# Step sizes of a state-space scan by one softplus function, with `du` written two steps sooner

**Trace summary.** One profiled execution on the slowest core, in us unless ns is written; L12 is line 12 of the kernel. 1 busy time (PEld: TensorE's weight loads), 2 busy tenths in 40 slices (PEclk: granted clock), 3 DMA queues, 4 the chain that ended last, 5 costly groups with the idle time before them and its releaser, 6 DMA issues.

```text
span 507.3 us, 4398 instructions; the slowest of 8 cores (499.9 to 507.3 us)
## 1 busy us (share of the span) xinstructions
PE 388.9 (77%) x1429; PEld 183.8 (36%) x1429; DVE 384.5 (76%) x448; ACT 221.0 (44%) x300; POOL 159.2 (31%) x104
## 2 busy tenths in 40 slices
PE   1528999996887899697689784668254888778897
PEld 1104455323375335392133221212112543333654
DVE  3767747779577305547996999989999999994692
ACT  3466735885422428346437492655232422110100
POOL 0210001122000000061441663645224558691380
PEclk9999959999699798756669955868555899999999
DMA  7760600031000003782166694683455685100510
GB/s 156 167 155 1 143 14 0 2 85 27 1 1 1 1 0 95 172 203 49 29 156 164 134 239 114 176 206 85 114 122 148 184 207 133 33 0 1 156 59 32
DMA packets 17169, 47.77 MB, mean 94 GB/s; under 512 B 4749, under 2 KB 6443, under 8 KB 16927
## 3 DMA queue, kind: packets, MB, share of 16 engines
q1 hardware_dynamic: 17147, 47.49, 38.1%
HBM read 31.69 MB, written 2.62 MB: 68 GB/s over the span
## 4 chain that ended last, share of the span: by engine, by line
DVE 25%; PE 21%; issue 7%; DMA 7%; POOL 3%; SPq 2%; ACT 1%; POOLq 0%; DVEq 0%; ACTq 0%
DVE delta_rows L2009 9%; DMA late<-du_scratch 6%; PE spare L1608 5%; DVE late L1361 4%; PE ysum L1739 3%; PE ysum L173 2%; PE spare L1739 2%; DVE late L1419 2%; PE ysum L1597 2%; DVE late L2009 2%; POOL late L1403 2%; DVE early L2034 1%; PE delta_rows L1760 1%; PE delta_rows L151 1%; PE ysum L183 1%
## 5 line engine op out<-in xcount | busy, mean ns | idle before, releaser
L1403 POOL TENSOR_TENSOR late<-late,early 128x1024 f32<-128x1024 f32 x45 | 93.5, 2089 | 156.1 <-PE ysum L1597 75.4
L2009 DVE TENSOR_TENSOR_SCAN delta_rows<-delta_rows,late 128x1024 f32<-128x1024 f32 x42 | 96.0, 2286 | 15.2 <-POOL late L1403 8.0
L1894 ACT ACTIVATE delta_rows<-delta_rows,w_nega 128x1024 f32<-128x1024 f32 x48 | 52.2, 1088 | 111.2 <-PE delta_rows L1760 111.1
L1760 PE MATMUL delta_rows<-dstk,w_sel 96*128 96x512 f32 x96 | 47.3, 582 | 51.3 <-DVE late L1419 42.2
L1419 DVE TENSOR_TENSOR late<-delta_rows,early 128x1024 f32<-128x1024 f32 x42 | 51.3, 1221 | 1.2
L1760 PEld LDWEIGHTS delta_rows<-dstk,w_sel 96*128 96x128 f32 x96 | 19.4, 244 | 85.9 <-DVE late L1419 50.1
L1597 PE MATMUL ysum<-late,w_ysel 128*32 128x512 f32 x192 | 43.0, 806 | 0.7 <-DVE late L1419 0.7
L1739 PE MATMUL spare<-late,w_wconv 128*128 128x384 f32 x80 | 28.8, 497 | 4.0 <-DVE late L1361 4.0
L1608 PE MATMUL spare<-early,w_wconv 96*96 96x512 f32 x64 | 31.5, 646 | 0.0
L936 PE MATMUL h<-early,late 128*96 128x512 f32 x48 | 27.4, 653 | 4.5 <-DVE late L598 4.5
L610 DVE SCALAR_TENSOR_TENSOR early<-early,late,h 96x512 f32<-96x512 f32 x24 | 17.7, 738 | 13.4 <-ACT early L825 13.0
(11 more groups left out here) (256 smaller groups left out, 704.5 us busy)
## 6 DMA issues: line engine op xcount, KB each, us to landing
late<-du_scratch SPq DMA_DIRECT2D x48, 512.0 KB, 5.8
dstk<-early SPq DMA_DIRECT2D x16, 192.0 KB, 3.9
early<-late SPq DMA_DIRECT2D x21, 128.0 KB, 2.4
late<-late SPq DMA_DIRECT2D x4, 567.0 KB
early<-bc_scratch SPq DMA_DIRECT2D x4, 512.0 KB, 7.4
late<-late SPq DMA_DIRECT2D x4, 504.0 KB, 5.4
du_scratch<-early SPq DMA_DIRECT2D x4, 384.0 KB, 3.3
late<-late SPq DMA_DIRECT2D x2, 697.5 KB, 6.9
```

What stands on the lines that cost most here:

```text
L1403: engine.tensor_tensor(hs[q % 6][:], du[q % 3][:], bst[par][:], ALU.mult).then_inc(s_dbu[k].sem, 1)
L1760: mm = nc.tensor.matmul(pd[q % 2][:, half(h)], sel, dstk[j][:, half(h)], start=True, stop=True)
L1894: nc.scalar.activation(pd[q % 2][:], pd[q % 2][:], ACT.Exp, scale=env["nega"][:, c * NG + g:c * NG + g + 1]).then_inc(s_da.sem, 1)
L2009: nc.vector.tensor_tensor_scan(state(img, q)[:], pd[q % 2][:], hs[q % 6][:], 0.0, ALU.mult, ALU.add).then_inc(s_h.sem, 1)
```

**Timings so far.**

| what | value |
|---|---|
| time, median of 3 (lowest to highest) | 511.61 us (510.11 to 515.22) |
| the profiled execution: its time, and its span on the slowest core | 509.33 us, 507.3 us |
| spans of the 8 cores | 499.9 to 507.3 us |
| busy: TensorE, VectorE, ScalarE, GpSimd | 77%, 76%, 44%, 31% |
| chain that ended last, by engine | VectorE 25%, TensorE 21%, issue 7%, DMA 7%, GpSimd 3%, ScalarE 1% |

**Task.**

```python
# layer 1, set-up of its weights
m = jax.nn.softplus(mats[i])
# layer 3, per image: L = 1024 pixels in sequence, D_INNER = 192 channels, 16 states each
x_conv = silu(xc)
dt, B_ssm, C_ssm = jnp.split(x_dbl, [DT_RANK, DT_RANK + D_STATE], axis=-1)
dt_lin = dt @ W_dt.T + b_dt
delta = jax.nn.softplus(dt_lin + b_dt)
def step(h, inp):
    u_t, d_t, B_t, C_t = inp
    dA = jnp.exp(d_t[..., None] * A)
    h = dA * h + (d_t * u_t)[..., None] * B_t[:, None, :]
    y_t = jnp.einsum('bdn,bn->bd', h, C_t)
    return (h, y_t)
```

**Change tried.**

`log(1 + exp(-|z|))` with a correction of the rounding, plus `max(z, 0)`, is replaced by ScalarE's `Softplus`, both in the set-up and for the step sizes. For the step sizes it is taken twice straight from PSUM, once into `sl` as float32 and once into `sw` rounded to the high part; VectorE keeps the product with `u` and the subtraction that gives the low part. `du` is written at step 3 instead of 5 and 17 instead of 19, and the stacks at steps 5 and 19 instead of 7 and 21. In the first turn the product and the low part now come after four of the eight products of spectra instead of after six.

```diff
 # set-up, VectorE
-            ch.link(nc.vector.scalar_tensor_tensor(out=sp_t[:, 0, :], in0=pm[:], scalar=-1.0, in1=pm[:], op0=ALU.mult, op1=ALU.max))
             v.wait_ge(act, 1)
-            ... four more VectorE instructions on sp_t, the last of which writes msp
 # set-up, ScalarE
-            nc.scalar.activation(sp_t[:, 1, :], sp_t[:, 0, :], ACT.Exp, scale=-1.0).then_inc(act, 1)
-            nc.scalar.activation(sp_t[:, 3, :], sp_t[:, 1, :], ACT.Ln, bias=1.0).then_inc(act, 1)
             a.wait_ge(loaded, n_loads)
+            nc.scalar.activation(msp[:], pm[:], ACT.Softplus).then_inc(act, 1)
             nc.scalar.activation(tf[:], pf[:], ACT.Tanh).then_inc(act, 1)
 # queue of DMAs
+                    if scan and q == 3:
+                        write_du(b, par, 1)
                     if scan and q == 5:
-                        write_du(b, par, 1)
-                    if scan and q == 7:
                         stacks(b, 1)
...
+                        if q == 17:
+                            write_du(b + 1, 1 - par, 0)
                         if q == 19:
-                            write_du(b + 1, 1 - par, 0)
-                        if q == 21:
                             stacks(b + 1, 0)
 # ScalarE
-                def absolute(f, c):        # Abs and Relu, each for two halves, from PSUM
-                def exponential(f, c):     # Exp, then Identity with bias 1
-                def logarithm(f, c):       # Ln
-                def upper(f, c):           # copy rounded to the high part
+                def step_sizes(f, c):
                     for j in range(2):
                         wait(a, s_stk[j], f, c * 16 * 2)
+                    wait(a, s_delta, f, c)
+                    bias = env["bdt2"][:, c:c + 1]
                     for h in range(2):
                         wait_full(a, use, f"step{c}", h)
+                        nc.scalar.activation(sl[:, half(h)].bitcast(F32), use.bank(f"step{c}", h)[0:DC, :], ACT.Softplus, bias=bias).then_inc(s_step.sem, 1)
+                    for h in range(2):
+                        was_read(nc.scalar.activation(sw[:, half(h)], use.bank(f"step{c}", h)[0:DC, :], ACT.Softplus, bias=bias), f"step{c}", h)
...
-   chunk 1: absolute q 0, exponential q 1, logarithm q 3, upper q 6
+   chunk 1: step_sizes q 0
-   chunk 0 of the next image: absolute q 15, exponential q 16, logarithm q 17, upper q 20
+   chunk 0 of the next image: step_sizes q 15
 # VectorE
-                def rounding(fc, f, c):    # sv = (sv - 1) - sw
-                def log1p(fc):             # sl = (sl - ln_one) - sv
-                def step_sizes(fc):        # sl = sr + sl
-                def step_times_u(fc, uf, c):
+                def step_times_u(f, c, uf):
+                    wait(v, s_step, f, 2 * c + 2)
+                    wait(v, s_duw, f, c * 16)
                     nc.vector.tensor_tensor(sv[:], sl[:].bitcast(F32), uf[c][:], ALU.mult).then_inc(s_delta.sem, 1)
-                def lower(f, c):
-                    wait(v, s_hi, f, c + 1)
+                def lower(f, c, use):
+                    for h in range(2):
+                        wait_read(v, use, f"step{c}", h)
                     nc.vector.tensor_tensor(sl[:], sl[:].bitcast(F32), sw[:].bitcast(F32), ALU.subtract).then_inc(s_lo.sem, 1)
...
-   chunk 1: rounding q 4, log1p q 4, step_sizes q 5, step_times_u q 5, lower q 7
+   chunk 1: step_times_u q 2, lower q 3
-   chunk 0 of the next image: rounding q 18, log1p q 18, step_sizes q 19, step_times_u q 19, lower q 21
+   chunk 0 of the next image: step_times_u q 16, lower q 17
```

More of the change, by code:

```diff
@@ L225, in setup @@
         mask = sb("mask", [128, 32])
-        sp_t = sb("sp_t", [128, 4, 36])
         msp = sb("msp", [128, 36])
@@ L244, in _ @@
             v.wait_ge(loaded, n_loads)
-            ch.link(nc.vector.scalar_tensor_tensor(out=sp_t[:, 0, :], in0=pm[:], scalar=-1.0, in1=pm[:], op0=ALU.mult, op1=ALU.max))
-            marks["abs"] = ch.n
             v.wait_ge(act, 1)
[L249 to L254, removed]
             nc.vector.tensor_copy(env["m0"][:], msp[0:C, 0:3])
@@ L282, in _ @@
             blocks(env["w2"][r].rearrange("p s (o c) -> p (s o) c", c=32), r, lin[r, 0, :], 9)
-            v.wait_ge(act, 3)
+            v.wait_ge(act, 2)
             ch.link(nc.vector.tensor_tensor(env["w2"][0:C], w2u[:], tf[:, 0:3].unsqueeze(2).broadcast_to([C, G3, C]), ALU.mult))
@@ L295, in _ @@
         def _(a):
-            a.wait_ge(dve, marks["abs"])
-            nc.scalar.activation(sp_t[:, 1, :], sp_t[:, 0, :], ACT.Exp, scale=-1.0).then_inc(act, 1)
-            a.wait_ge(act, 1)
-            nc.scalar.activation(sp_t[:, 3, :], sp_t[:, 1, :], ACT.Ln, bias=1.0).then_inc(act, 1)
             a.wait_ge(loaded, n_loads)
+            nc.scalar.activation(msp[:], pm[:], ACT.Softplus).then_inc(act, 1)
             nc.scalar.activation(tf[:], pf[:], ACT.Tanh).then_inc(act, 1)
@@ L1195, in stage_c @@
         sw, sl = (early.take([DC, L]).bitcast(F32R) for n in range(2))
-        sv, sr = (early.take([DC, L]) for n in range(2))
+        sv = early.take([DC, L])
         dstk = [ctx.enter_context(nc.sbuf_tensor(f"dstk{j}", [DC, L], F32R)) for j in range(4)]
-        ones, ln_one, eps = (early.take([C, 1]) for n in range(3))
+        eps = early.take([C, 1])
         st2, st3 = env["st2"], early.take([C, 24])
@@ L1246, in stage_c @@
         bank_read = [sem(f"bank{i}_read") for i in range(SPARE)]
-        s_ln = Signal(sem("softplus_ln"), 2)
+        s_step = Signal(sem("step_sizes"), 4)
         s_delta = Signal(sem("delta_done"), 2)
-        s_hi = Signal(sem("hi_done"), 2)
         s_lo = Signal(sem("lo_done"), 2)
@@ L1273, in stage_c @@
         tail_chain = sem("tail_chain")
-        act_chain = Signal(sem("c_act_chain"), 8)
-        late_chain = sem("late_chain")
-        FIRST_LINKS, FRONT_LINKS, TAIL_LINKS, LATE_LINKS = 3, 6, 3, 3
+        FRONT_LINKS, TAIL_LINKS = 3, 3
         block = ctx.enter_context(nc.Block())
@@ L1579, in back @@
                     mm.then_inc(s_cy, 1)
-            t.wait_ge(ready, 3)
+            t.wait_ge(ready, 2)
             def skip_term(b, c, uc):
@@ L1793, in _ @@
         def _(a):
-            a.wait_ge(ready, 3)
-            nc.scalar.activation(ln_one[:], ones[:], ACT.Ln).then_inc(ready, 1)
+            a.wait_ge(ready, 2)
             def turn(b, use, front=False, scan=False, tail=False):
@@ L1815, in deviation @@
                     was_read(nc.scalar.activation(st[:, 17:18], use.bank(name, 0)[0:C, 0:1], ACT.Sqrt, bias=eps[:, 0:1]), name, 0)
-                def absolute(f, c):
-                    bias = env["bdt2"][:, c:c + 1]
+                def step_sizes(f, c):
                     for j in range(2):
                         wait(a, s_stk[j], f, c * 16 * 2)
+                    wait(a, s_delta, f, c)
+                    bias = env["bdt2"][:, c:c + 1]
                     for h in range(2):
                         wait_full(a, use, f"step{c}", h)
-                        z = use.bank(f"step{c}", h)[0:DC, :]
-                        nc.scalar.activation(sw[:, half(h)].bitcast(F32), z, ACT.Abs, bias=bias).then_inc(act_chain.sem, 1)
-                        was_read(nc.scalar.activation(sr[:, half(h)], z, ACT.Relu, bias=bias), f"step{c}", h)
-                def exponential(f, c):
[L1830 to L1834, removed]
-                def logarithm(f, c):
-                    wait(a, act_chain, f, 4 * c + 4)
-                    nc.scalar.activation(sl[:].bitcast(F32), sv[:], ACT.Ln).then_inc(s_ln.sem, 1)
-                def upper(f, c):
-                    wait(a, s_delta, f, c + 1)
-                    nc.scalar.copy(sw[:], sl[:].bitcast(F32)).then_inc(s_hi.sem, 1)
+                        nc.scalar.activation(sl[:, half(h)].bitcast(F32), use.bank(f"step{c}", h)[0:DC, :], ACT.Softplus, bias=bias).then_inc(s_step.sem, 1)
+                    for h in range(2):
+                        was_read(nc.scalar.activation(sw[:, half(h)], use.bank(f"step{c}", h)[0:DC, :], ACT.Softplus, bias=bias), f"step{c}", h)
                 def silu(c):
@@ L1871, in first_turn @@
                         low_out(h)
[L1872 to L1876, removed]
+                    step_sizes(0, 0)
                     for h in range(2):
@@ L1880, in first_turn @@
                     evacuate("gate1", gate1[0], slice(0, DC), ACT.Silu)
-                    a.wait_ge(front_chain, FIRST_LINKS)
-                    nc.scalar.copy(sw[:], sl[:].bitcast(F32)).then_inc(s_hi.sem, 1)
                     keep(0)
@@ L1914, in turn @@
                         if q == 0:
[L1915 to L1921, removed]
+                            step_sizes(b, 1)
                     if front:
@@ L1930, in turn @@
                         if q == 15:
[L1931 to L1937, removed]
+                            step_sizes(f, 0)
                         if q == 21:
@@ L1954, in _ @@
             nc.gpsimd.memset(seq_dt[:, 0:KCONV - 1], 0.0).then_inc(ready, 1)
```

(61 more changed lines are left out.)

**After the run.** New time over old: 0.9729, so faster.

The kernel takes 496.72 us (median of 4, 493.91 to 507.26) where the kernel before takes 510.86 us (median of 4, 509.42 to 515.22): the ratio is 0.9729, with a 95% interval of 0.9665 to 0.9793. The profiled execution took 498.38 us, its slowest core spanned 496.3 us, and the eight cores spanned 487.1 to 496.3 us. Ratios and mean spans leave out executions in which the cores of one die were slowed.

What follows compares the result with a forecast made beforehand. The prediction took VectorE to bound the kernel where the change acts. Savings of 11.0 to 16.6, 4.4 and 2.1 us summed to 17.5 to 23 us; about 60% of the middle, 12.6 us, gave 499.0 us, range 490.0 to 507.0 us.

Steps and rivals of the forecast that it cites:

- the start: Before the first scan step and in the set-up: 4.4 us and 2.1 us saved, 6.5 us together.
- The first turn: Before the first scan step: the stack lands before TensorE finishes its other work, removing a 4.41 us idle gap; 4.4 us saved.
- The set-up: Softplus, ready at 7.09 us, would be ready at 5.02 us by the function alone: 2.1 us of a serial stretch.
- The three later places: Where step sizes are made inside the scans: three VectorE instructions go at each place, all on the chain; 11.0 to 16.6 us.
- two PSUM buffers should hide: ScalarE's new block, four activations between 1.28 us table loads: the slack of two PSUM buffers should hide most of it.
- The rival named in the prediction: ScalarE's block stalls scans 4 us at three places, du-load waits: 512 or 514 us; within 1%: 0.12, slower: 0.05.
- The discount to 60%: About 60% of the summed terms' middle, 12.6 us, taken because VectorE also waits in the scans for DRAM, GpSimd and ScalarE.
- The write of `du` two steps sooner: In the scans: the earlier write gets out of the way of the next image's loads; counted as nothing by itself.

**Why the total was right, and its terms were not.**

The forecast was 499.0 us and the measured time is 496.72 us, a ratio of 0.9729 (0.9665 to 0.9793) to the kernel before. The direction and the size held. The way to them did not: the forecast took most of the gain from VectorE's shorter work inside the scans, 11.0 to 16.6 us, and little from the start, 6.5 us. The runs show the reverse: 3.2 us inside the scans and 9.9 us from the start, by the mean of the eight cores' spans. That the total was so near is luck.

**The main cause is the first turn, where the first image's step sizes are made ahead of the scans.** With only that put into the kernel before, it took 501.1 us, a ratio of 0.9811 (0.9736 to 0.9885), and the mean of the eight spans fell by 9.5 us, from 503.6 to 494.0. The whole change brings 13.1 us by that mean (503.4 to 490.4).

- *The first turn: "4.4 us saved, no more, since TensorE is then the limit".* The mechanism was right and the term too small. From the first matmul of the first turn to the first spreading matmul of the scan it took about 41.6 us before and 36.7 with that part changed (mean of the cores), so 4.8 us came as forecast. A second part was missed: a limiting engine can itself get faster. TensorE's idle gap (4.41 us on the slowest core, 4.3 us as a mean) is gone, and the granted clock falls to its lower level later in the program's work. From the first spreading matmul to the second it took 9.9 us before and 6.7 with the first turn alone changed. TensorE had no idle time there in either, so these 3.2 us are the clock's. The remaining 1.5 us of the 9.5 are not accounted for by these two; in the profiled execution the first turn also began 1.3 us earlier (165.3 against 166.6 us), although nothing ahead of it was edited. What the throttle reacts to is not shown: the clock also fell in the changed kernel, some us later, while TensorE was busy throughout. The Trainium skill, "TensorE: Matmul & The Clock Gate", Part 1, describes a gate that gives 1.2 GHz after idleness and 2.4 GHz under load. The kernel before agrees with its idle gap; the later fall under work does not, and there the rows decide.

- *The set-up: 2.1 us.* Its end did come earlier, by 1.6 us at the first matmul of the next layer (13.5 to 11.9 us). At the end little was left: adding the set-up to the first turn changed the mean span from 494.0 to 493.5 us. A serial stretch at the start was taken to be serial with all that follows. By the first matmul of the first turn the kernels with and without the new set-up are 0.5 us apart (164.9 and 165.3 us), so the rest is lost in the two layers between.

- *The three later places: 11.0 to 16.6 us, "all on the chain".* This is the step that failed. VectorE's work shrank as forecast: the three instructions taken away had taken 13.5 us at the three places together (mean of the cores), and all five that made step sizes went from 23.5 to 11.4 us. But the new making of step sizes inside the scans brought only 3.2 us by the mean span (493.5 to 490.4 us). Waits took the place of the work, and two costs of the change itself account for most of them. With both taken away, the mean span fell by 12.2 us instead (493.5 to 481.3); 2.0 of these stand ahead of the first scan step and need not come from the edit, and the granted clock was 0.879 against 0.866, so about 10 us belong to the scans.

- *The first of these costs is the table loads of ScalarE, which "two PSUM buffers should hide".* With Relu in place of Softplus inside the scans, so that only the loads went, the kernel took 493.5 us and the mean span fell by 5.1 us. They were charged at the first steps of each image, 3.0 and 2.7 us, and hidden at step 15. The kernel before has as many loads inside the scans, but none of them left VectorE idle on any core: behind them VectorE still had the old step sizes to work on. What is new is where they stand, all in one block, with the next scan waiting. The rival named in the prediction, a stall of 4 us at three places that turns the gain to nothing, was thus partly true, but it met a larger gain from the start. The Trainium skill, "ScalarE: Activation LUTs", section "What ACT_TABLE_LOAD costs", puts a load at about 1,283 ns and a whole switch, with a drain, at about 2.66 us. The load agrees at 1.28 us; here the next activation starts 0.01 us after it and the load 0.02 us after the last one, so the measurement decides for 1.28 us for each switch.

- *The second cost was not in the prediction at all.* Taking two columns and a tile away moved the tiles behind them, and GpSimd's product of 128x1024 went from 2.00 to 2.35 us, 45 times. Two unused words put it back to 2.00 us. That alone left the time at 497.0 us, not separable, with a mean span 2.5 us lower; on top of Relu it took the kernel from 493.5 to 487.3 us and the mean span down by 4.0 us, part of which may be a higher granted clock (0.879 against 0.872). GpSimd is not the limiting engine, but it holds VectorE up. The timeline of the changed kernel, core 0:

```profile
331.53 2.35 POOL L1387 TENSOR_TENSOR late<-late,early 128x1024 f32<-128x1024 f32 x1 [6.58 <-PE ysum L1581]
331.82 3.14 DVE L1982 TENSOR_TENSOR early<-early 96x1024 f32<-96x1024 f32 x1
```

VectorE's product, 1.21 us elsewhere, starts 0.29 us behind GpSimd's and ends 1.08 us after it: it did nearly all its work once GpSimd was through. The Trainium skill, "SBUF — State Buffer", section "Who interferes with whom", says that a VectorE instruction with two SBUF inputs contends with a GpSimd instruction that reads SBUF; this pair of rows agrees.

- *The discount to 60%* was meant for waits on DRAM, GpSimd and ScalarE in general. It brought the total near the measured one because a term that was too large and one that was too small met in it. That is luck: it names no cause.

- *The write of `du` two steps sooner, counted as nothing:* put back, the kernel took 499.5 us, a ratio of 0.9791 (0.9746 to 0.9836), with a mean span 0.9 us higher and the first scan step of image 1 at the same time, 317.4 against 317.5 us. Nothing contradicts the step, and a cost of up to 2 or 3 us stays open.

The middle place, where the next image's step sizes are made late in the scan of the first one, gave almost nothing even so. Steps 12 to 24 of image 0 take 49.7 us in the changed kernel and 48.8 us with both costs gone, against 50.5 us where step sizes are made the old way. Three instructions that had taken 5.4 us there are gone (mean of the cores), but the two that stay, the product with `u` and the low part, went from 1.21 and 1.69 us to 2.41 and 2.63 us in their new steps, where they run beside GpSimd's products. Timeline of the changed kernel, core 0, with two such products and the low part:

```profile
292.03 5.63 POOL L1387 TENSOR_TENSOR late<-late,early 128x1024 f32<-128x1024 f32 x2 [0.89 <-DMA late<-du_scratch]
292.42 3.04 DVE L1988 TENSOR_TENSOR early<-early 96x1024 fp32r<-96x1024 f32 x1
```

So 2.1 us of the 5.4 came back in longer instructions, which no run tested by itself. Behind it, the chain of waits of the changed kernel runs through ScalarE's next block, the gates of the next image with their own table load (the kernel before has that block too), before the first scan step of image 1:

```profile
309.03 1.28 ACT L1793
310.33 0.60 ACT early L1793
...
310.98 1.98 PE spare L1613 x4
...
312.97 0.59 ACT early L1793
...
313.59 1.28 ACT L1854
...
314.88 1.10 ACT delta_rows L1854
```

That this block takes the rest was read from the chain, not tested.

**What to carry to other kernels.**

When instructions are taken off the busiest engine, price what replaces them on the other engines where it is placed: four activations between two table loads kept ScalarE from the next exponential for 5.0 us, and the loads took back 5 us of what VectorE had saved. A load that was hidden behind the old work is not hidden once that work is gone. After removing any tile, compare the durations of instructions that were not edited; here the place of some tiles cost 2.5 to 4.0 us, as much as the three places in the scans brought together. And work ahead of a gap in the limiting engine is worth more than the gap when that engine's clock has two levels: 4.8 us of waiting went, and 3.2 us of faster matmuls came with it.

**What the runs showed of the hardware.**

GpSimd's float32 product of 128x1024 takes 2.00 or 2.35 us depending on where its operands lie; a shift of one input by 8 bytes switches between them. On the eight cores the mean was 2,034 to 2,109 ns before and 2,437 to 2,482 ns after. VectorE's same product on the same tiles took 1.20 to 1.24 us in both where nothing held it up, and GpSimd's product of 128x768, whose tiles did not move, 1,816 and 1,818 ns.

A softplus activation on 96x512 from PSUM costs no more than the Abs and Relu that it replaces: two take 1.26 us back to back, and one of Relu by itself took 0.68 us. Only its table sets it apart.

With the first turn changed, TensorE kept 0.81 of its clock from 204 to 208 us, when the first spreading matmul had come at 202.34 us, and then fell to 0.50 while it was busy without a pause; in the kernel before it was at 0.50 from the first full stretch after its gap.
